# Two units between ScalarE's last square and its root, and GpSimd's weights one pair up, in a four-layer graph network

### What is the reference?

```python
# h = relu(layernorm(x)) of the layer's input, adj 64 x 128 x 128, all f32
hi = jnp.einsum('bsh,hk->bsk', x, W1[:H])
hj = jnp.einsum('bsh,hk->bsk', x, W1[H:])
h = jax.nn.relu(hi[:, :, None, :] + hj[:, None, :, :] + b1)
y = jnp.einsum('bijk,kl->bijl', h, W2) + b2
y = (y - mean(y)) * rsqrt(var(y) + 1e-5) * gamma + beta
out = jnp.einsum('bij,bijh->bih', adj, y)
```

### What was edited?

ScalarE takes the banks of a pair in another order (first group's second bank, rest of its first bank, second group's first bank, second group's second bank). It then forms two units ahead of the root and one behind it, where it formed one ahead and two behind. GpSimd makes the weights of pair m one pair up in its order: they stood between the hidden units of groups 2m+6 and 2m+7 and now stand between those of groups 2m+4 and 2m+5. The fill ahead of the loop and the end behind it are changed to fit.

```diff
                 pool.wait_ge(z_ready, 2 * g + 2)
                 pool_hidden(g + RING, k + RING)
-                weights(g // 2 + 1)
+                weights(g // 2 + 2)
                 pool.wait_ge(z_ready, 2 * g + 4)
                 pool_hidden(g + RING + 1, k + RING + 1)
 
             for g in range(SLOTS):
                 pool_hidden(g, g - HEAD)
+            pool.wait_ge(beta_added, CHUNKS + SLOTS)
+            for g in range(SLOTS, SLOTS + 2):
+                if g == SLOTS + 1:
+                    weights(0)
+                pool_hidden(g, g - HEAD)
             pool.wait_ge(a_part2, CHUNKS)
-            for g in range(SLOTS, RING):
-                pool_hidden(g, g - HEAD)
-            weights(0)
+            pool_hidden(RING - 2, RING - 2 - HEAD)
+            weights(1)
+            pool_hidden(RING - 1, RING - 1 - HEAD)
...
-            weights(PAIRS - 3)
+            weights(PAIRS - 2)
             scale_u(0, 0, 0)
             residual2(0, 0, 0)
-            weights(PAIRS - 2)
+            weights(PAIRS - 1)
             scale_u(1, 1, 0)
             residual2(1, 1, 0)
-            weights(PAIRS - 1)
...
                 squares(group_at(it, k), k, 1, range(QUAD))
-                squares(group_at(it, k + 1), k + 1, 0, range(QUAD))
                 act.wait_ge(pair_stats, group_at(it, k) // 2 + 1)
                 squares(group_at(it, k), k, 0, range(2, QUAD))
+                squares(group_at(it, k + 1), k + 1, 0, range(QUAD))
                 squares(group_at(it, k + 1), k + 1, 1, range(QUAD))
                 if more:
-                    act_hidden(group_at(it, k + RING), k + RING, on_act(k + RING)[:1])
+                    act_hidden(group_at(it, k + RING), k + RING, on_act(k + RING))
+                    act_hidden(group_at(it, k + RING + 1), k + RING + 1, on_act(k + RING + 1)[:1])
                 deviation(it * (BODY // 2) + (HEAD + k) // 2, k)
                 if more:
-                    act_hidden(group_at(it, k + RING), k + RING, on_act(k + RING)[1:])
-                    act_hidden(group_at(it, k + RING + 1), k + RING + 1, on_act(k + RING + 1))
+                    act_hidden(group_at(it, k + RING + 1), k + RING + 1, on_act(k + RING + 1)[1:])
```

### Where does the old version spend its time?

One profiled execution on the slowest core, in us unless ns is written; L12 is line 12 of the kernel. 1 busy time (PEld: TensorE's weight loads), 2 busy tenths in 40 slices (PEclk: granted clock), 3 DMA queues, 4 the chain that ended last, 5 costly groups with the idle time before them and its releaser, 6 DMA issues.

```text
span 2692.5 us, 76447 instructions
## 1 busy us (share of the span) xinstructions
PE 2563.7 (95%) x19585; PEld 2351.7 (87%) x19585; DVE 2595.9 (96%) x10403; ACT 2592.2 (96%) x16835; POOL 2564.1 (95%) x7329
## 2 busy tenths in 40 slices
PE   6879999999999999999999999999999999999977
PEld 4569999999999999999999999999999999999965
DVE  7859999999999999999999999999999999999998
ACT  5879999999999999999999999999999999999966
POOL 4689999999999999999999999999999999999965
PEclk9989999999999999999999999999999999999989
DMA  4410000000000000000000000000000000000012
GB/s 99 118 25 7 7 7 4 7 7 7 7 4 7 7 7 7 4 7 7 7 6 6 7 7 7 4 7 7 7 7 4 7 7 7 7 4 22 2 36 75
DMA packets 77831, 39.31 MB, mean 15 GB/s; under 512 B 28624, under 2 KB 77392, under 8 KB 77392
## 3 DMA queue, kind: packets, MB, share of 16 engines
q1 hardware_dynamic: 77392, 34.43, 4.9%
HBM read 23.93 MB, written 10.49 MB: 13 GB/s over the span
## 4 chain that ended last, share of the span: by engine, by line
ACT 87%; DVE 5%; issue 3%; PE 3%; POOL 1%; DMA 1%; SPq 0%; DVEq 0%; POOLq 0%; ACTq 0%
ACT JUNK L553 66%; ACT ARENA L539 16%; ACT STD L545 3%; PE PS L887 1%; ACT ARENA L485 1%; DVE ST L617 1%; DVE ARENA L766 1%; DMA ARENA<-in_adj 1%; POOL ARENA L396 1%; DVE X L862 0%; DVE X L848 0%; DVE MV L623 0%; DVE NM L633 0%; PE PS L934 0%; PE PS L935 0%
## 5 line engine op out<-in xcount | busy, mean ns | idle before, releaser
L396 POOL TENSOR_SCALAR ARENA<-NA,PB 128x128 f32<-128x128 f32 x6656 | 2307.4, 369 | 0.0
L766 DVE SCALAR_TENSOR_TENSOR ARENA<-PS,W,ARENA 128x128 f32<-128x128 f32 x8064 | 2132.7, 335 | 0.0
L553 ACT ACTIVATE JUNK<-PS 128x128 bf16<-128x128 f32 x7168 | 1923.8, 451 | 13.6 <-PE PS L975 13.5
L553 ACT ACTIVATION_READ_ACCUMULATOR JUNK<-PS 128x1 f32 x7168 | 1887.5, 384 | 0.0
L975 PE MATMUL PS<-NW2C,ARENA 128*128 128x128 f32 x13312 | 1821.5, 275 | 0.0
L975 PEld LDWEIGHTS PS<-NW2C,ARENA 128*128 128x128 f32 x13312 | 1738.3, 192 | 32.6
L969 PE MATMUL PS<-AROWS,SEL 128*128 128x512 bf16 x2048 | 782.7, 382 | 49.5 <-DVE ARENA L766 5.5
L539 ACT ACTIVATE ARENA<-NA,PB 128x128 f32<-128x128 f32 x1536 | 723.0, 560 | 1.0 <-POOL ARENA L361 1.0
L975 PEld LDWEIGHTS PS<-W2C,ARENA 128*128 128x128 f32 x3072 | 499.8, 191 | 34.2 <-ACT ARENA L539 3.5
L975 PE MATMUL PS<-W2C,ARENA 128*128 128x128 f32 x3072 | 509.2, 275 | 3.2 <-POOL ARENA L396 3.2
L969 PEld LDWEIGHTS PS<-AROWS,SEL 128*128 128x128 bf16 x2048 | 200.4, 98 | 145.4 <-DVE ARENA L766 144.6
(11 more groups left out here) (100 smaller groups left out, 783.2 us busy)
## 6 DMA issues: line engine op xcount, KB each, us to landing
ARENA<-in_adj SPq DMA_DIRECT2D x32, 256.0 KB, 4.1
a_scratch<-ARENA SPq DMA_DIRECT2D x16, 384.0 KB, 3.5
AROWS<-a_scratch SPq DMA_DIRECT2D x64, 96.0 KB, 2.2
X<-in_x SPq DMA_DIRECT2D x16, 256.0 KB, 4.0
ADJS<-in_adj SPq DMA_DIRECT2D x64, 64.0 KB, 1.8
out_x<-X SPq DMA_DIRECT2D x16, 256.0 KB, 2.4
W<-in_L_gnn_W SPq DMA_DIRECT2D x4, 64.0 KB, 2.7
B0R<-in_L_gnn_b SPq DMA_DIRECT2D x1, 64.0 KB, 4.6
```

The costliest lines, as they stand in the source:

```text
L396: ins = nc.gpsimd.tensor_scalar(HID[:, slot(k), u, :], NA[:, g // GPG * P:g // GPG * P + P], PB[:, j:j + 1], -BIG, ALU.min, ALU.max)
L553: ins = nc.scalar.activation(JUNK[:, b % (BANKS // 2), u, :], PS[:, b, u * P:u * P + P], ACT.Square, accum_out=VAR[:, slot(k) * UG + i, 2:3])
L766: ins = nc.vector.scalar_tensor_tensor(out=part, in0=z, scalar=W[:, pslot(k), w:w + 1], in1=part, op0=ALU.mult, op1=ALU.add)
```

### How fast was the old version?

| | |
|---|---|
| time, median of 3 | 2695.25 us |
| profiled execution, its own time | 2694.54 us |
| its span | 2692.5 us |
| busy in 700 to 1100 us: PE / DVE / ACT / POOL | 392.57 / 396.58 / 400.00 / 399.36 us |
| chain that ended last | ACT 87%, DVE 5%, issue 3%, PE 3% |

### What was predicted before the run?

The prediction took ScalarE to pace the pair loop at 4.69 us, with GpSimd almost level at 4.67 us capping the gain. 512 x (4.69 - 4.67), some 8 us, with nothing counted for start and tail, gave 2687 us, range 2679 to 2697.

### Did it help?

The edit hardly moved the run time (-0.3%).

The changed kernel takes 2685.08 us (median of 6 runs, 2684.27 to 2686.15) against 2693.34 us for the kernel before (6 runs, 2690.54 to 2698.61): 8.3 us less, ratio 0.997, 95% interval 0.9959 to 0.9981. Its profiled execution took 2684.54 us with a span of 2682.5 us.

What follows compares the result with a forecast made beforehand.

Steps and rivals of the forecast that it cites:

- Step 1: Pair loop, ScalarE: the root waits about 0.13 us a pair on the last square; a second unit fills it, worth 66 us.
- Step 2: Pair loop, GpSimd: its work, near 4.67 us a pair on average, limits the gain to 512 x (4.69 - 4.67), some 8 us.
- Step 3: Tail and start: weights one pair up drop one pair from the tail, the start gives up as much; nothing counted.
- the shorter lead of GpSimd over TensorE: Odd group's first bank: TensorE takes it about 4 us after the weights, GpSimd's six units need 2.1 us; lead should hold.
- The feared tighter lock: Pair loop: VectorE, ScalarE and GpSimd lock more tightly, losing 0.02 us a pair, 2706 us; chance of slower 0.12.

### Why the time was right and the reasons were wrong

The forecast was 2687 us, 8 us less; measured were 2685.08 us, 8.3 us less. The agreement of the two sizes is luck: the 8 us forecast in the steady pairs did not appear, and the 8 us measured came from a place for which nothing was counted.

**Main cause.** The change gives GpSimd's first two weights earlier in its one-time fill, the first at 164.9 us and not 171.7 us. With the changed loop and the old fill the kernel took 2693.47 us against 2693.08 us before, so the loop without the new fill is worth nothing. With GpSimd's part alone it took 2685.45 us, the whole gain; with ScalarE's part alone 2694.34 us, none. With only the first weights moved in the kernel before it took 2690.06 us, 3.0 us less (ratio 0.9991, 0.9982 to 0.9999): the second weights stood 26 units behind and came at 173.4 us, against 169.6 us with the whole change. From GpSimd's first unit to its fourth weights it is 33.7 us before and 25.7 us after; past that point both kernels run at 4.69 us a pair.

**How the 8.0 us divide.** From GpSimd's first unit the first weights came after 17.8 us before (171.72 - 153.88) and after 11.7 us now, 6.1 us sooner. VectorE had waited 5.9 us for them with all eight banks full, and TensorE about 5.3 us for a bank. The second to the third weights took 7.0 us before and 4.7 us now, 2.3 us more saved: TensorE came back from its idle time at a granted clock of 0.50 (eight matmul records 1.91 us against 1.05 us later on) and ScalarE waited up to 6.9 us for it. From one bank's first matmul to the next's it was 2.1 us then (173.17 to 175.28 us) and 1.1 us later (179.16 to 180.27 us), and ScalarE's first square after the wait came behind two such banks, so about 2 of the 2.3 us are the clock's, an estimate. 6.1 + 2.3 = 8.4 us, less 0.4 us that the second weights had made up.

**Step 1, failed: ScalarE's root waits 0.13 us on the last square, and a second unit fills it, so that ScalarE alone would come down to 4.56 us a pair.** The start of the root was indeed held for the last square: in each of 380 steady pairs it came 0.03 us behind the end of that square's read, as at 1405.83 and 1405.86 us. But the hold was 0.09 us and not 0.13: behind a unit the next start comes after 0.29 us where nothing holds it, and the forecast had set the 0.38 us against the 0.25 us of a square. And a start held back is not an empty engine. ScalarE's records overlap: the unit that started at 1405.48 us lasted until 1406.12 us, beyond the root's start. By the ends of the records the root adds 0.20 us, both before, where its start was held, and after, where it was not. The second unit removed the hold at the root, and a hold of the same size appeared at the next pair's first square, which in each of 380 pairs now started 0.04 us behind the end of a matmul of TensorE. Neither left ScalarE without work: over 380 steady pairs of either kernel the ends advance by 0.2585 us for a square with its read, 0.289 us for a unit and 0.203 us for the root, wherever they stand, and 14 x 0.2585 + 3 x 0.289 + 0.203 = 4.69 us is the whole pair. What a held start gives up, the next records catch up by being shorter (the first square behind the single unit took 0.51 us after the last one ahead of it had taken 0.60 us). With the reordering of ScalarE alone the kernel took 2694.34 us against 2693.08 us, no gain.

The Trainium skill, Perfetto Trace Analysis, section Optimizing Scalar/DVE Operations, gives the data-access overhead of such an operation as engine-busy time and says that the profiled latency is about twice this, since the half of the write acknowledgement overlaps with the next instruction. This trace agrees in kind, in that records overlap: a square's record lasted 0.45 us on average before the change while squares started every 0.25 us.

**Step 2, failed: GpSimd's 4.65 us with a longer batch in eight sets the pair at 4.67 us, so 512 x 0.02 us, some 8 us, are gained.** (The rounded terms give 10 us.) The pair stayed at 4.689 us, as ScalarE, which did not get faster, still set it. GpSimd was not the limit: with one of its 13 units left out of each pair the kernel gained nothing beyond the change (ratio to before 0.9975, against 0.997), and GpSimd waited 0.34 us a pair for the reciprocal. ScalarE was: with one of its three units left out the kernel took 2655.51 us against 2687.47 us before, and the pair 4.632 us against 4.676 us with GpSimd's unit left out on the same chip. The size read for GpSimd was not bad: if GpSimd sets the 4.632 us there, they are about 4.66 us on the chip of the result, an estimate from its first 33 units, which took 11.28 and 11.36 us. It never came into play.

**Step 3, failed: the shorter lead drops one pair from the tail, "where the start gives up as much, so I count nothing".** This was the term that held the whole gain. It took the start to lose what the tail gains, as if forming fewer units first would only make GpSimd wait. The rows of the start say otherwise: the first reciprocal began at 165.55 us and GpSimd, still forming units, took it up at 171.72 us. No row of that stretch was brought into the sum.

**Held: the shorter lead of GpSimd over TensorE does no harm.** The wait of TensorE for a unit of GpSimd is 3.2 us, once, at the start, before and after. The feared tighter lock, which would have made it slower, did not come: in 700 to 2300 us neither ScalarE nor GpSimd has idle time of note.

**Left open.** Which of VectorE and GpSimd holds the pair at 4.632 us once ScalarE is relieved isn't settled by these runs, as both are shown busy throughout. That GpSimd's fill takes 11.28 us for 33 units on the chip of that run, 0.7% less than on the chip of the result, speaks for a difference of the chips, and no kernel was profiled on both.

### What carries over to other kernels?

Where a loop of hundreds of equal steps is balanced, read its fill with the same care: the first item that all others wait for may stand behind work that nobody needs yet, and a stall there also costs the engines behind it their pace. Compare when an input was ready with when it was taken up: 6 us between reciprocal and weights were most of the gain here. A start that is held back is no loss while the engine still works off earlier instructions: where records overlap, compare their ends before counting a gap between starts, and test an engine's limit by taking one of its instructions out. Compare such a test with a run on the same chip.

### What did the runs show of the hardware?

Five microseconds without a matmul cost more than themselves. Before the change the granted clock in 160 to 180 us was 0.79 of full speed and after it 1.00, in kernels with the same matmuls. Behind 5.3 us of idle time it was 0.50 in 173 to 177 us, the level of 1.2 GHz, and the matmuls over a whole bank were recorded with 0.61 to 0.63 us; in 179 to 181 us it was 1.00, the level of 2.4 GHz, and they were recorded with 0.38 us. The Trainium skill, TensorE: Matmul & The Clock Gate, section What's actually happening, says that the throttled state is the default and that activity releases it; this trace agrees, with the fall behind the idle time and the return a few products later.

ScalarE's records grow along a row of like instructions and are shorter again behind a held start. Between 1406.67 and 1410.43 us before the change the records of 14 like squares grew from 0.40 to 0.51 us: they started every 0.25 us and ended every 0.26 us. So neither the duration of such a record nor the spacing of starts is the engine's cost; the spacing of ends was, and it gave the pair's 4.69 us.

An engine off the limit can look saturated. GpSimd was shown busy for 399.36 of 400 us in the changed kernel, and for 370.96 us with a unit left out of every pair, at the same ratio to the kernel before within the intervals. Nor is the mean of its records a measure of its pace: in 700 to 1100 us it was 369 ns a unit in the kernel before and 390 ns, on another chip, in the one with ScalarE's order alone, at 4.689 us a pair both times.
